# Moving a projection piece between steps, spreading the last element's values by TensorE products, and normalising attention by query halves

## What was changed

The last of the four KV pieces of element `f` is projected at step 40 instead of 42 and its bias added before the group norm's reciprocal; the query projection is cut into two halves at steps 42 and 46 and goes to bank 5 instead of 7; step 42 becomes light. The last element's values are no longer spread by DMAs: for each digit `j`, two products of 32 rows with a constant matrix of ones put them into PSUM bank 0 or 7, from where DVE reads them. The matrix is made once, on GpSimd, with eight DMAs. The attention's denominators are inverted and multiplied in two halves of the queries, and the output product starts on a half when it is there.

```diff
-LIGHT = (2, 4, 8, 10, 12, 20, 24, 26, 28, 38, 48, 50)
+LIGHT = (2, 4, 8, 10, 12, 20, 24, 26, 28, 38, 42, 48, 50)
-KV_STEP = [30, 32, 40, 42]
+KV_STEP = [30, 32, 40, 40]
+DIGIT_BANK = (0, 7)
...
-                            spread_v(c, range(HD) if it < hi else LAST_SPREAD[0])
+                        if step == 18 and c is not None and it < hi:
+                            spread_v(c)
...
+                nc.gpsimd.memset(spread_rows[:, :, :], 0.0)
+                nc.gpsimd.tensor_copy(one_of[:, :, :], heads_turned[:, :].rearrange("p (h a) -> p h a", a=1)
+                                      .broadcast_to([P, 16, HD])).then_inc(picked.sem, 1)
+                pool.wait_ge(picked.sem, 1)
+                for n in range(HD):
+                    rows_of = slice(16 * n, 16 * n + 16)
+                    pool.dma_start(spread_rows[rows_of, n % 2, :], one_of[rows_of, :, :].rearrange("p h d -> p (h d)"))\
+                        .then_inc(rows_in.sem, 16)
...
+            def spread_by_product(c, j):
+                if j == 0:
+                    pe.wait_ge(v_ready.sem, v_ready.at(c))
+                    pe.wait_ge(td1_ready.sem, td1_ready.at(c))
+                    pe.wait_ge(rows_in.sem, rows_in.at(0))
+                if j >= 2:
+                    pe.wait_ge(a_ready.sem, a_ready.at(c, j - 1))
+                p0 = 32 * (j % 4)
+                for m in range(EC):
+                    last = mm(halves(DIGIT_BANK[j % 2])[:, m, :], spread_rows[p0:p0 + 32, j // 4, :],
+                              v_c[p0:p0 + 32, m, 1:L + 1])
+                last.then_inc(digit_done.sem, 1)
...
-            def gather(c, part):
+            def gather(c, part, last=False):
                 for j in range(4 * part, 4 * part + 4):
+                    if last and j + 4 < HD:
+                        spread_by_product(c, j + 4)
                     pe.wait_ge(y_ready.sem, y_ready.at(c, j + 1))
...
                         pe.wait_ge(xm_ready.sem, xm_ready.at(c, 3))
                         product(wsq["Wk"], xm[0], 5, k_done)
+                        if b is None:
+                            spread_by_product(c, 0)
+                            spread_by_product(c, 1)
...
                         product(wsq["Wr"], xm[3], R_BANK[b is None], r_done)
+                        if b is None:
+                            spread_by_product(c, 2)
...
                         product(wsq["Wg"], xm[4], G_BANK[b is None], g_done, (1,))
+                        if b is None:
+                            spread_by_product(c, 3)
...
-                    if step == 46:
-                        pe.wait_ge(kv_biased.sem, kv_biased.at(f))
-                        project_q(f, 7)
+                    if step == 42:
+                        if c is not None:
+                            pe.wait_ge(std_ready.sem, std_ready.at(c))
+                        else:
+                            pe.wait_ge(kv_biased.sem, kv_biased.at(f, 2))
+                        project_q(f, 5, (0,))
+                    elif step == 46:
+                        project_q(f, 5, (1,))
...
-                nc.vector.reciprocal(den_t[:, :, :], den_t[:, :, :]).then_inc(den_turned.sem, 1)
...
+                for lc in range(LC):
+                    part = slice(P * lc, P * lc + P)
+                    nc.vector.reciprocal(den_t[:, :, part], den_t[:, :, part]).then_inc(den_turned.sem, 1)
+                    dve.wait_ge(den_turned.sem, den_turned.at(b, lc + 1))
+                    if lc == 0:
+                        dve.wait_ge(attn_in.sem, attn_in.at(b))
+                    nc.vector.tensor_tensor(attn_t[:, :, part], attn_t[:, :, part], den_t[:, :, part], ALU.mult)\
+                      .then_inc(attn_normed.sem, 1)
...
-            def state_pass(c, j):
...
+            def state_pass(c, j, last=False):
+                if last:
+                    dve.wait_ge(digit_done.sem, digit_done.at(c // B, j + 1))
+                    nc.vector.tensor_tensor(vs[:, j, :, 1:L + 1], k_c[:, :, :], halves(DIGIT_BANK[j % 2]), ALU.mult)\
+                      .then_inc(a_ready.sem, 1)
```

More of the change, by code:

```diff
@@ L57 @@
 KV_BANK = (5, 5, 6, 7)
-KV_STEP = [30, 32, 40, 42]
+KV_STEP = [30, 32, 40, 40]
 A_ROUND, B_ROUND = 33, 10
+DIGIT_BANK = (0, 7)
 FILLERS = {4: 12, 10: 24, 12: 7, 16: 6, 36: 2, 38: 3, 44: 13, 48: 11, 50: 8}
-LAST_SPREAD = ((0, 2, 4, 6, 7), (1, 3, 5))
 FIRST_KEYS = 32
@@ L140, in build @@
         eps = sb("eps", [P, 2])
+        one_of = sb("one_of", [P, 16, HD])
+        spread_rows = sb("spread_rows", [P, 2, P])
         minus_half = sb("minus_half", [P, LC])
@@ L247, in build @@
         den_seen = sig("den_seen")
-        den_in, den_turned, attn_normed, wo_done = sig("den_in", 16 * GROUPS), sig("den_turned"), sig("attn_normed"), sig("wo_done", 2)
+        den_in, den_turned, attn_normed, wo_done = sig("den_in", 16 * GROUPS), sig("den_turned", LC), sig("attn_normed", LC), sig("wo_done", 2)
         xb_ready, x0_ready = sig("xb_ready"), sig("x0_ready")
@@ L260, in build @@
         spread_in = [sig(f"spread_in{j}", 16) for j in range(HD)]
-        spread_last = {j: sig(f"spread_last{j}", 16) for j in LAST_SPREAD[1]}
+        picked, rows_in, digit_done = sig("picked"), sig("rows_in", 16 * HD), sig("digit_done", HD)
         a_ready, s_ready, y_ready = sig("a_ready", HD), sig("s_ready", HD), sig("y_ready", HD)
@@ L306, in spread_done @@
         def spread_done(c, j):
[L308 to L312, removed]
+            return spread_in[j].sem, spread_in[j].at(c - (c + 1) // B)
         def spread_digit(eng, j, done):
@@ L508, in all_turns @@
                             shift_to_stack(b, 1)
-                        if step == 18 and c is not None:
-                            spread_v(c, range(HD) if it < hi else LAST_SPREAD[0])
+                        if step == 18 and c is not None and it < hi:
+                            spread_v(c)
                         if step == 20 and f is not None:
@@ L610, in mixed @@
                   .then_inc(xm_ready.sem, 1)
[L612 to L616, removed]
             def first_state(c, part):
@@ L682, in all_turns @@
                             first_state(c, 1)
-                        else:
-                            spread_rest(c)
                     if c is not None:
@@ L775, in exp_tile, with first_states @@
                 nc.scalar.activation(probs[turn_step % NP][t][0:w, :, :], ps[t][0:w, :, :], ACT.Exp).then_inc(exped.sem, 1)
[L777 to L783, removed]
+            def first_states(c):
+                act.wait_ge(gathered.sem, gathered.at(c - 1))
+                nc.scalar.activation(vs[:, :, :, 0], s_init[:, :, c % B, :].rearrange("p e j -> p j e"), ACT.Copy)\
+                  .then_inc(s_begun.sem, HD // 2)
             def side(step, b, c, d):
@@ L808, in side @@
                     if step == 16:
+                        first_states(c)
                         act.wait_ge(v_done.sem, v_done.at(c))
@@ L815, in side @@
                         nc.scalar.activation(k_c[:, :, :], halves(5), ACT.Copy).then_inc(k_ready.sem, 1)
-                        first_state(c, 0)
                     elif step == 24:
@@ L819, in side @@
                         nc.scalar.activation(r_c[:, :, :], halves(R_BANK[1]), ACT.Copy).then_inc(r_ready.sem, 1)
[L820 to L823, removed]
                 if step == 30:
@@ L868, in project_kv, with project_q @@
                 last.then_inc(kv_proj.sem, 1)
-            def project_q(a, to):
+            def project_q(a, to, parts=range(EC)):
                 pe.wait_ge(xt_in.sem, xt_in.at(a))
-                for m in range(EC):
+                for m in parts:
                     for e in range(EC):
@@ L977, in last_mix @@
                 last.then_inc(xxx_done.sem, 1)
-            def gather(c, part):
+            def spread_by_product(c, j):
[11 more added lines that the diff above has]
+            def gather(c, part, last=False):
                 for j in range(4 * part, 4 * part + 4):
+                    if last and j + 4 < HD:
+                        spread_by_product(c, j + 4)
                     pe.wait_ge(y_ready.sem, y_ready.at(c, j + 1))
                     p0 = 32 * (j % 4)
-                    last = mm(bank(5)[p0:p0 + 32, :], (heads_up if part else heads)[:, :], vs[:, j, :, 0:L],
+                    last_one = mm(bank(5)[p0:p0 + 32, :], (heads_up if part else heads)[:, :], vs[:, j, :, 0:L],
                               part == 0, part == 1)
-                last.then_inc(gathered.sem, 1)
+                last_one.then_inc(gathered.sem, 1)
             def score_rows(step, it, lo, general):
@@ L1037, in side @@
                             pe.wait_ge(prepared.sem, 1)
-                        pe.wait_ge(attn_normed.sem, attn_normed.at(c))
-                        product_rows(attn_t, w_o, 5, wo_done)
+                        for lc in range(LC):
+                            pe.wait_ge(attn_normed.sem, attn_normed.at(c, lc + 1))
```

(36 more changed lines are left out.)

## The computation

```python
# layer 0, cross attention
q = x @ Wq + bq;  k = ctx @ Wk + bk;  v = ctx @ Wv + bv
attn = softmax(q @ k.T / sqrt(8) + mask)          # 32 heads, 1601 keys
x0 = layernorm(attn @ v @ Wo + bo + x) * gamma + beta

# layer 1, recurrent
xa = layernorm(x0);  sx = shifted(xa) - xa
xxx = tanh((xa + sx * maa_x) @ maa_w1) @ maa_w2       # five mixes
xk, xw, xv, xr, xg = xa + sx * (maa_stack + xxx)
w = exp(-exp(time_decay + tanh(xw @ td_w1) @ td_w2))
r, k, v, g = xr @ Wr.T, xk @ Wk.T, xv @ Wv.T, silu(xg @ Wg.T)
for t in range(256):                                  # state s: [head, i, j]
    a = k[t][:, :, None] * v[t][:, None, :]
    out[t] = sum_i r[t][:, i] * (u * a + s)[:, i, j]
    s = a + w[t][:, :, None] * s
x1 = x0 + groupnorm(out) * g @ Wo.T
xc = layernorm(x1); ...                               # channel mix
y = x1 + sigmoid(xr2 @ Wfr.T) * (relu(xk2 @ Wfk.T) ** 2 @ Wfv.T)
```

## Where the time went without the edit

| what | before |
|---|---|
| median of three runs | 1161.53 us |
| profiled execution, its span | 1163.91 us, 1162.1 us |
| busy share of the span PE, ACT, DVE, POOL | 90%, 74%, 51%, 28% |
| 450 to 600 us: PE, ACT busy of 150 us, granted clock | 145.76 us, 126.91 us, 1.00 |
| 600 to 750 us: PE, ACT busy of 150 us, granted clock | 145.87 us, 126.75 us, 1.00 |
| last attention output copied out of PSUM | 1050.50 us |
| 1090 to 1121 us: PE, DVE busy of 31 us, granted clock | 19.98 us, 21.29 us, 0.78 |
| first pass over a digit begins, last scan begins (last element) | 1095.10 us, 1117.21 us |
| idle time of DVE before its first scan of the last element | 1.54 us |
| GpSimd's setup copies begin their last group (1.46 us), first output product of PE | 167.12 us, 176.15 us |

### Profiler output for the unedited kernel

How to read it: one execution, slowest core, us unless ns; L and a number is a source line. 1 busy time by engine, 2 the same in 40 slices (tenths; PEclk the granted TensorE clock), 3 DMA queues, 4 the chain that set the end, 5 groups by cost and what they waited for, 6 DMA issues and landing times.

```text
span 1162.1 us, 17967 instructions
## 1 busy us (share of the span) xinstructions
PE 1041.7 (90%) x7026; PEld 356.1 (31%) x7026; DVE 588.2 (51%) x948; ACT 862.3 (74%) x947; POOL 320.6 (28%) x359
## 2 busy tenths in 40 slices
PE   3298989999999999999999999999998999878866
PEld 2031223323333233323332333323331233214413
DVE  5040116555647365754655564736575364545373
ACT  2279888888888888888888888888888888880110
POOL 3670061233214131415123321414141002400320
PEclk8599999999999999999999999999999999988676
DMA  4946024722545233803472254523260045000400
GB/s 143 220 125 153 9 83 98 151 31 71 119 71 116 72 80 65 159 7 90 101 147 35 72 119 71 115 73 72 66 101 16 7 101 79 5 14 14 58 16 12
DMA packets 68876, 91.65 MB, mean 79 GB/s; under 512 B 9664, under 2 KB 49648, under 8 KB 68784
## 3 DMA queue, kind: packets, MB, share of 16 engines
q1 hardware_dynamic: 64608, 85.25, 33.3%
q0 software_dynamic: 2480, 4.12, 1.8%
q10 hardware_dynamic: 1696, 1.06, 0.4%
HBM read 50.74 MB, written 18.62 MB: 60 GB/s over the span
## 4 chain that ended last, share of the span: by engine, by line
PE 56%; ACT 17%; issue 14%; DVE 6%; DMA 3%; POOL 2%; ACTq 1%; SPq 0%; POOLq 0%; DVEq 0%
PE psum L861 55%; ACT probs L775 14%; DVE vs L1428 1%; DMA vs<-v_c 1%; ACT L832 1%; POOL xm L609 1%; ACT L775 1%; ACTq L299 1%; POOL vs L632 1%; POOL vs L623 1%; DMA q_stack<-q_stacked 1%; PE psum L951 1%; ACT xm L832 0%; ACT xm L829 0%; PE psum L882 0%
## 5 line engine op out<-in xcount | busy, mean ns | idle before, releaser
L775 ACT ACTIVATE probs<-psum 128x1024 f32<-128x1024 f32 (+1 forms) x832 | 798.5, 1022 | 184.8 <-PE psum L861 182.2
L861 PE MATMUL psum<-probs,v_aug 128*9 128x512 f32 (+1 forms) x3328 | 425.9, 603 | 1.3 <-DVE o_raw L1352 1.2
L861 PE MATMUL psum<-q_stack,k_stack 64*128 64x512 bf16 (+1 forms) x1750 | 323.6, 392 | 58.6 <-ACT probs L775 44.6
L861 PEld LDWEIGHTS psum<-q_stack,k_stack 64*128 64x128 bf16 (+1 forms) x1750 | 84.2, 95 | 476.9 <-ACT probs L775 384.4
L1435 DVE TENSOR_TENSOR_SCAN vs<-w_c,vs 128x514 f32<-128x514 f32 x64 | 102.6, 1602 | 21.6 <-POOL vs L623 17.0
L632 POOL TENSOR_TENSOR vs<-r_c,vs 128x512 f32<-128x512 f32 x64 | 86.5, 1361 | 95.5 <-DVE tmp L1412 53.9
L609 POOL TENSOR_TENSOR xm<-tmp,xa 128x512 f32<-128x512 f32 x40 | 45.5, 1156 | 226.4 <-DVE tmp L1404 226.4
L861 PEld LDWEIGHTS psum<-probs,v_aug 128*9 128x9 f32 (+1 forms) x3328 | 58.4, 89 | 149.3 <-issue 141.3
L1352 DVE COPY o_raw<-psum 128x512 f32<-128x512 f32 x32 | 22.1, 691 | 111.6 <-PE psum L861 111.6
L596 POOL TENSOR_TENSOR rstd<-moments,eps 128x2 f32<-128x2 f32 x24 | 4.7, 197 | 237.8 <-DVE moments L1370 237.8
L1404 DVE SCALAR_TENSOR_TENSOR tmp<-psum,chan,sx 128x256 f32<-128x256 f32 x80 | 33.7, 478 | 59.7 <-PE psum L861 58.8
(11 more groups left out here) (181 smaller groups left out, 1023.9 us busy)
## 6 DMA issues: line engine op xcount, KB each, us to landing
vs<-v_c SPq DMA_DIRECT2D x61, 257.0 KB, 7.3
ctx_t<-in_mask SPq DMA_DIRECT2D x8, 1601.0 KB, 6.6
k_stacked<-k_parts SPq DMA_DIRECT2D x48, 200.1 KB
ctx_t<-in_ctx_t SPq DMA_DIRECT2D x24, 400.0 KB, 6.3
k_stack<-k_stacked SPq DMA_DIRECT2D x31, 300.2 KB, 6.4
q_stack<-q_stacked SPq DMA_DIRECT2D x31, 192.0 KB, 6.8
q_stacked<-q_parts SPq DMA_DIRECT2D x88, 64.0 KB, 3.3
ctx_t<-in_ctx_t SPq DMA_DIRECT2D x8, 401.0 KB, 6.4
```

The source lines that it names most:

```text
L775: nc.scalar.activation(probs[turn_step % NP][t][0:w, :, :], ps[t][0:w, :, :], ACT.Exp).then_inc(exped.sem, 1)
L861: return nc.tensor.matmul(dst, lhsT, rhs, start=start, stop=stop)
```

## A guess before measuring

The tensor engine was taken to bound the eight attention turns, busy 97% mid-span, with nothing overlapping in the last element's tail. 1161.5 - 7 - 1.9 - 2.5 = 1150 us; predicted 1151 us, range 1144 to 1158.

## Measured

Change in run time: -1.4%.

The changed kernel took 1147.4 us (median of four runs, 1138.77 to 1151.7) against 1161.26 us for the kernel before (1158.51 to 1165.46). The ratio is 0.986, with a 95% interval of 0.9833 to 0.9888. The profiled execution took 1151.7 us and its span is 1149.8 us, 12.3 us less than before.

A forecast was written before the change was run, and what follows sets the result against it.

The forecast's parts named there:

- 7 and 4.4 us: Turns: 1.3 us off each of five or six, about 7; last element's tail: 1.9 by halves, 2.5 in VectorE's chain.
- work put into PE's idle time is time saved: Around step 40: the last KV piece, 1.61 us, fills PE's idle time; half the query projection takes its old place.
- two small blocks starve ScalarE less than one large block: In the turns: two projection blocks of about 1 us starve ScalarE less than one of 2 us.
- sixteen products of 3.35 us: Around step 40, after PE's 1.43 us wait: products against 1.91 us elsewhere, taken as ScalarE holding PE up.
- the prediction's 2.9: Around step 40: about 2.9 us of idle PE in a turn, by ScalarE's table load for the square root.
- The spreading by products: Last element's tail: VectorE's waits before its scans go, chain from 1095.1 to 1119.3 us shrinks by about 2.5 us.
- 2.1 us for those beside GpSimd: VectorE's chain in the tail: scans that share with GpSimd stay at 2.1 us.
- the digits come earlier than VectorE needs them: Tail: a digit by two K=32 products costs PE about 1.13 us, earlier than VectorE needs it.
- The normalisation by halves: Tail: output product, 3.78 us, begins after half of the 3.35 us reciprocal and overlaps the other half: about 1.9 us.
- The setup on GpSimd: Before the first output product: eight DMA issues of about 0.6 us and two small operations fit in 7.6 us, costing nothing.

## Afterwards

### Why the prediction was right, and where its reasons were not

**Main cause.** The change is 13.9 us faster (1161.26 to 1147.4 us) because of two groups of edits of about the same weight. The moves in the turns alone (KV piece, halved query projection, light step 42) took the kernel from 1164.29 to 1155.92 us, 8.4 us; the two edits of the tail alone took it from 1162.31 to 1152.57 us, 9.7 us, of which the spreading by products gave 6.0 us when alone and the normalisation by halves 3.0 us. (Each is compared with the runs of the kernel before that were taken with it.) Both groups were forecast, with 7 and 4.4 us, and the forecast of 1151 us held. That it came so near was in part luck: the reason given for the 7 us fell when it was tested, the tail was worth twice its forecast, and the two groups alone gave 18.1 us in sum where the whole change gave 13.9.

**The moves in the turns: right size, wrong mechanism.** The prediction said that PE's idle time behind ScalarE's table loads would be filled by the KV piece, 1.3 us in a turn. A turn at full clock did shrink, from 125.9 to 124.8 us at the same PE work. But with the KV piece alone moved the kernel took 1163.59 us against 1162.31 us, a ratio of 1.0005 (0.9986 to 1.0023), and a full-clock turn stayed at 125.93 us. The step that failed is "work put into PE's idle time is time saved". In this stretch ScalarE sets the pace. Between its first table load and the group norm's output product it stood idle for 1.64 us before and for 1.74 us with the piece alone, 0.87 us each time behind sixteen products with the values that PE ran ahead of the next score tiles. PE's waits for exponentials changed only their places: 1.95 us before, all at step 40, and 2.02 us with the piece alone, 1.49 of it two steps later. It took the light order of step 42 and the halved projection besides: ScalarE then ran six exponentials in a row, 5.67 us, its idle time in the stretch fell to 0.86 us, and the group norm's output product came 0.82 us earlier (11.80 instead of 12.62 us after the first table load). A further 0.34 us had come by the channel mix's first product (25.43 instead of 26.59 us after the table load), with the query projection of 1.13 us instead of 1.99 us at step 46 in between. The light order and the halving were not run apart, so how the gain divides between them is open; the remark in the prediction that two small blocks starve ScalarE less than one large block points to the right place, as a side remark.

The Trainium skill, page "ScalarE: Activation LUTs", section "What ACT_TABLE_LOAD costs", states that each switch to another set of functions has such a load, of about 1283 ns, the same for every set. The trace agrees: the two loads around the square root take 1.28 us each.

**A row misread.** The prediction took sixteen products of 3.35 us, against 1.91 us elsewhere, as 1.4 us of hidden idle time. The clock of that moment says otherwise. Windows of the kernel before, at that place and at the same place one turn earlier (columns: length, PE busy, PE weight loads, DVE, ACT, POOL, granted clock, share of DMA, GB/s):

```profile
770.00:773.40 3.40, 3.40 (x18) 0.44 (x16) 2.59 (x5) 1.63 (x2) 0.00 (x0) 0.51 0.02 5
...
643.90:646.10 2.20, 2.18 (x20) 0.46 (x22) 2.10 (x5) 1.80 (x2) 0.00 (x0) 1.00 0.04 7
```

PE was busy all the time, at 1.2 GHz; a turn earlier the same sixteen products took 1.90 us. The idle time there is 1.95 us (1.43 and 0.52), not the prediction's 2.9.

**The spreading by products: right direction, sized too small.** The prediction gave 2.5 us; alone it made the kernel 6.0 us faster (ratio 0.9934, 0.9909 to 0.9959), and the trace shows 4.91 us of that between the first pass over a digit and the end of the last scan, 24.19 us before and 19.28 us with the products. The waits before the first and third scan went, 2.70 us. The prediction put them down to the spread by DMAs, and the trace bears that out: VectorE waited for ScalarE's copy of the initial state, and that copy for the DMA, as in this row of the kernel before:

```profile
1102.63 0.21 ACT L782 ACTIVATE vs<-s_init 128x4 f32<-128x4 f32 x1 [4.95 <-DMA vs<-v_c]
```

With the spreading alone changed, the eight multiplications fell from 6.65 to 5.36 us in sum, which the prediction left out: before, two of them took 1.30 us while GpSimd was multiplying, and with the digit read from PSUM all take 0.66 to 0.69 us. GpSimd's row beside the slow multiplication at 1108.25 us of the kernel before:

```profile
1107.83 1.18 POOL L632 TENSOR_TENSOR vs<-r_c,vs 128x512 f32<-128x512 f32 x1 [1.16 <-DVE vs L1435]
```

In the whole change GpSimd was multiplying from 1098.16 to 1104.59 us, and the multiplication at 1102.99 us took 0.67 us beside it. Three multiplications of before that had begun about 0.16 us ahead of GpSimd's took 0.66 to 0.67 us with both inputs in SBUF, too. The eight scans fell from 13.27 to 12.28 us in sum, where the prediction had kept 2.1 us for those beside GpSimd; they took 1.44 to 1.98 us. The rest of the 6.0 us isn't explained by a row, and it is within the interval. The product of one digit took 1.13 us, as the prediction had it. That the digits come earlier than VectorE needs them held but for the first: in the whole change its multiplication began at 1093.52 us, released by the product, when the keys had been ready since 1092.99 us.

The Trainium skill, page "SBUF — State Buffer", section "Who interferes with whom", says that a VectorE instruction with two SBUF inputs contends with a GpSimd instruction that reads SBUF, and that one with at most one SBUF input, outside the modes that use two ports, doesn't. The trace agrees: the multiplication of two SBUF tiles took 1.30 us when GpSimd's was already running, and the one with a PSUM input 0.67 us.

That the added products pay by keeping PE busy, and so the clock high, was tested and falls: sixteen products of the same shape that nobody reads, added to the kernel before, gave a ratio of 1.0002 (0.9981 to 1.0022).

**The normalisation by halves: held within the noise.** Forecast were 1.9 us, as the output product would begin after half of the reciprocal and overlap the other half; alone it gave 3.0 us (ratio 0.997, 0.9955 to 0.9986, which is 1.6 to 5.2 us). The trace of the halves alone shows 1.42 us of it: from the copy of the last output to the sum behind the output product 10.24 us against 11.66, with the product at 1.2 GHz in both. The whole change takes 9.27 us there, with the product at 2.4 GHz.

**The setup on GpSimd: held.** It was to cost nothing, as it fits in ahead of the first output product. Eight DMA issues took 3.95 us, and the last setup copy ended 2.8 us before the product that waits for it.

**The sum of the parts.** 8.4 and 9.7 us make 18.1 us, 4.2 us more than the 13.9 us of the whole change. This isn't clear of the noise: the ratios 0.9913 (0.9889 to 0.9937) and 0.990 (0.986 to 0.9939) multiply to 0.981, the ends of their intervals to 0.975 and 0.988, and the whole change has 0.986 (0.9833 to 0.9888). (The ratios aren't quotients of the medians; by them the groups gave about 10 and 12 us and the whole change about 16.) So no run shows that the two groups take from each other. If they do, the clock is a candidate: in the two profiled kernels with the moves in the turns, 5 of 8 middle turns had a stretch at the lower clock, and in the six without them 5 of 24. The four runs of the whole change reached from 1138.77 us at a mean clock of 0.969 to 1151.7 us at 0.957. Whether PE's denser work lowers the clock, or these few profiles had it by chance, stays open, and no kernel was run to tell.

### What to carry to other kernels

Where two engines hand tiles to each other, idle time of one engine at one place isn't a gap that work can be put into for gain: follow where the wait goes next, and look at the idle time of the other engine. Before a long row is read as hidden idle time, look at the clock of that moment. Compare stages at the same granted clock, or by timed runs of each part alone; one pair of profiles put the whole gain into the tail, and the timed runs put nearly half of it into the turns. Reading one operand from PSUM halved the time of the two VectorE multiplications that had run into GpSimd's work in SBUF (1.30 to 0.67 us), and left the other six as they were.

### What the runs showed of the hardware

The granted clock fell for short moments in the middle of turns with PE 97% busy. In the kernel before it was 0.51 from 770.0 to 773.4 us; PE had waited 1.43 and 0.52 us for exponentials just before, and was busy all through it. The same two waits one turn earlier were followed by products at 1.00, so they alone don't bring it about. A turn with such a moment takes 1.5 to 1.7 us longer (126.3 against 124.8 us with all the moves, 127.6 against 125.9 us before). In the tail one stage, with the same instructions, took 27.1 us at a mean clock of 0.90 and 32.9 us at 0.72, about as much difference as the whole spreading by products was worth.

One digit, two products of 32 rows and 256 columns, kept PE busy for 1.13 us in the changed kernel. The first two digits, issued one behind the other from rows 0 to 31 and 32 to 63, took 1.14 us together, both at a clock of 1.00. So products from different groups of 32 rows ran at the same time here.
